# A four-layer hybrid kernel (state space scan, experts, attention, experts): start pieces in PSUM banks of their own, the front's work of the last chunk in another order, eps as the bias of ScalarE's root

## The edit

Four parts. (1) In `START`, the u pieces get banks 6, 7, 4 and 5, mixed 4 and 5, v 6 and 7, bT bank 0, turn 6 and 7, the pieces stand in another order, and the load of the exponential table with the decay rates is issued before v. (2) In the last chunk, the roots of the front go from step 111 to step 117 and stand in one row with silu of z (z's pieces earlier, silu at 117 instead of 121); both scalings of DVE go from steps 112 and 113 to 118; the normalising goes from step 116 on (two a step) to 121 on (three, three, three, three, two, two); the f pieces go two or three steps later; the drive of step 102 is made by ACT instead of DVE. (3) eps is a 128 x 1 tensor given to ACT's square root as bias, and the DVE additions go, in mamba, in both fronts and in attention. (4) In the expert layers the last group of lists is made before the first rows are transposed (in the first layer also ahead of ten of the weight turnings), DVE reads them before it scales the first rows, and `LATE` is 6 instead of 5.

```diff
-        MEASURE_AT, AGGREGATE_AT, ROOT_AT, SCALE_AT, NORMALISE_AT = FRONT + 1, FRONT + 9, FRONT + 15, FRONT + 16, FRONT + 20
+        MEASURE_AT, AGGREGATE_AT, SCALE_AT, NORMALISE_AT = FRONT + 1, FRONT + 9, FRONT + 22, FRONT + 25
+        LAST_SILU, BY_STEP = FRONT + 21, (0, 3, 6, 9, 12, 14, 16)
-        ACT_LATER = {"u": 2, "z": 3, "mixed": 2, "v": 3, "bT": 1, "turn": 2, "f": 3}
+        ACT_LATER = {"u": 2, "z": 3, "mixed": 2, "v": 3, "bT": 1, "turn": 2, "f": 2}
-        MAKERS = ('dddqqadpadaaadad', 'qdaaqaddaapppdaa')
+        MAKERS = ('dddqqadpadaaadad', 'qdaaqaddaapppdaa') * 3 + ('dddqqaapadaaadad', 'qdaaqaddaapppdaa')
-        F_AT = (25, 26, 27, 28)
+        F_AT, LAST_Z_AT = (27, 28, 29, 31), (15, 16, 17, 18)
         Z_AT, MIXED_AT, BT_AT = ((15, 18, 19, 22), (25, 25), 30)
-        START = [("u", 0, k, t, ()) for t in range(TB) for k in range(KB)]
-        START += [("mixed", 0, 0, t, ()) for t in range(TB)]
+        START = [("u", 0, 0, 0, ()), ("u", 0, 1, 0, ()), ("u", 0, 0, 1, ()), ("mixed", 0, 0, 0, ()),
+                 ("u", 0, 1, 1, ()), ("mixed", 0, 0, 1, ())]
+        START_BANK = {"u": (6, 7, 4, 5), "mixed": (4, 5), "v": (6, 7), "bT": (0,), "turn": (6, 7)}
             def std(first, end):
-                act.wait_ge(variance, end)
-                part = rstd[:, first * CT:end * CT]
-                act.activation(part, part, ACT.Sqrt).then_inc(std_done, 1)
+                act.wait_ge(dve_chain, 2 * CT * end + (1 if first else 0))
+                part = slice(first * CT, end * CT)
+                act.activation(rstd[:, part], moments[:, part, 1], ACT.Sqrt, bias=eps[:]).then_inc(std_done, 1)
-                if piece[:4] == ("v", 0, 0, TB - 1):
-                    act.preload_act_table_set("natural_log_exp_and_others")
-                    act.activation(decay_rate[:], decay_rate[:], ACT.Exp).then_inc(rate_exp, 1)
                 take(piece, number)
+                if piece[:4] == ("u", 0, KB - 1, TB - 1):
+                    act.preload_act_table_set("natural_log_exp_and_others")
+                    act.activation(decay_rate[:], decay_rate[:], ACT.Exp).then_inc(rate_exp, 1)
-                if n == ROOT_AT:
+                if n == LAST_SILU:
                     act.preload_act_table(ACT.Sqrt)
                     for q in range(2):
                         front["root"](act, q)
-                    act.preload_act_table_set("natural_log_exp_and_others")
-                if n % PERIOD == SILU:
+                if (n == LAST_SILU) if g + 1 == CHUNKS else (n % PERIOD == SILU):
                     silu(g)
-                    if n == SCALE_AT + q:
+                    if n == SCALE_AT:
                         front["scale"](dve, q)
         for i in range(QT * q, QT * (q + 1)):
             dve.bn_aggr(moments[:, i, :], stats[:, i, :]).then_inc(aggregated, 1)
-        dve.wait_ge(aggregated, QT * (q + 1))
-        dve.tensor_scalar(rstd[:, part(q)], moments[:, part(q), 1], LN_EPS, None,
-                          ALU.add).then_inc(variance, 1)
-    SCORES, LATE, MIDWAY = 4, 5, 6
+    SCORES, LATE, MIDWAY = 4, 6, 6
+        take_lists(3)
         scale_rows(0, 0)
-        take_lists(3)
+            for n in range(MIDWAY, MIDWAY + 4):
+                turn_weights(n)
+        lists(3)
+        if first_use:
+            for n in range(MIDWAY + 4, 2 * E):
                 turn_weights(n)
         turn_rows(0)
-        lists(3)
...
```

More of the change, by code:

```diff
@@ L202, in maker @@
         def maker(n):
[L203 removed]
+            return BY[MAKERS[n // NS][n % NS]]
         def made(n, *by):
@@ L221, in beside @@
             out += [("turn", g, 1, t, (TURN_AT[1],)) for t in range(TB)]
-            out += [("z", g, i // TB, i % TB, (Z_AT[i],)) for i in range(KB * TB)]
+            out += [("z", g, i // TB, i % TB, ((Z_AT if g + 1 < CHUNKS else LAST_Z_AT)[i],)) for i in range(KB * TB)]
             out += [("back", g, 0, t, (BACK_AT[0],)) for t in range(TB)]
@@ L250, in mamba @@
         BANK_OF, busy = [], [(-1, 0), (-1, 1)]
-        for kind, _, _, t, when in PIECES:
+        for kind, _, k, t, when in PIECES:
+            if not when:
+                BANK_OF.append(START_BANK[kind][t * KB + k if kind == "u" else t])
+                continue
             bank = t if kind in PAIRED else min(busy)[1]
-            busy[bank] = (when[-1] if when else -1, bank)
-            BANK_OF.append(bank)
+            busy[bank] = (when[-1], bank)
+            BANK_OF.append(PIECE + bank)
         FORMER = [max((m for m in range(n) if BANK_OF[m] == BANK_OF[n]), default=None)
@@ L606, in _ @@
                         drive_by_act(n + ahead, first, first + CT // 2)
+            for number, piece in enumerate(PIECES):
+                if piece[0] in ACT_LATER and piece[4] and piece[4][-1] + ACT_LATER[piece[0]] >= STEPS:
+                    take(piece, number)
             act.preload_act_table(ACT.Sqrt)
@@ L693, in _ @@
                                       ALU.mult).then_inc(rate_ready, 1)
-                    for g in range(TB + 1, BATCH * L // BANK):
+                    for g in range(2 * TB + 1, BATCH * L // BANK):
                         take_turned(g)
-                use(piece, number)
             dve.wait_ge(dt_ready, 1)
@@ L904, in _ @@
                 if kind == "bT":
-                    for g in range(TB + 1, BATCH * L // BANK):
+                    for g in range(3 * TB, BATCH * L // BANK):
                         turn(g)
@@ L918, in _ @@
                     unit(piece, number, i)
+                if (kind, k, t) == ("u", 1, 1):
+                    turn(TB + 1)
+                if (kind, t) == ("mixed", 1):
+                    turn(2 * TB)
+                if (kind, t) == ("v", 0):
+                    turn(2 * TB + 1)
+            pe.wait_ge(bT_ready, 1)
             def sum_state(n):
@@ L1721, in mixture, with attention @@
     return sync, gpsimd, scalar, vector, tensor, load
-def attention(nc, ctx, X, ident, room, front, x_loaded, wq, wk, wv, wo):
+def attention(nc, ctx, X, ident, eps, room, front, x_loaded, wq, wk, wv, wo):
     HD, DM = wq.shape
@@ L1874, in root @@
             part = slice(h * TB, (h + 1) * TB)
-            act.wait_ge(variance, h + 1)
-            act.activation(rstd[:, part], rstd[:, part], ACT.Sqrt).then_inc(std_done, 1)
+            act.wait_ge(chain, 2 * TB * (h + 1))
+            act.activation(rstd[:, part], moments[:, part, 1], ACT.Sqrt, bias=eps[:]).then_inc(std_done, 1)
         def normalise(first, end):
```

53 lines of the change are left out of this document (24 added, 29 removed).

## The program it belongs to

```python
x = x + mamba(layernorm(x))       # x: 2 x 2048 x 128, f32
x = x + experts(layernorm(x))
x = x + attention(layernorm(x))   # linear attention: Q, K, V, energy = K^T V, Q energy, wo
x = x + experts(layernorm(x))     # the same weights as the first time

def layernorm(x): return (x - mean(x)) / sqrt(var(x) + 1e-5)

def mamba(x):                     # 256 channels, 16 states
    u, z = split(x @ W_in); u = silu(conv4(u) + conv_b)
    low, B, C = split(u @ W_x); dt = softplus(low @ W_dt + b_dt)
    h[t] = exp(dt * A) * h[t-1] + dt * B[t] * u[t]       # A = -exp(A_log)
    return ((h * C).sum(states) + u * D) * silu(z) @ W_out

def experts(x):                   # 4096 tokens, 8 experts, each takes its 512 best tokens
    s = (tanh(x @ gate_w.T) + 1) / 2; top 512 tokens of each expert
    y = layernorm(rows) * gamma + beta
    return x + scatter_add((gelu(y @ fc1 + b1) @ fc2 + b2) * s)
```

## Baseline

| | |
|---|---|
| runs | 832.78, 832.06, 836.05 us |
| profiled execution | 831.78 us, of which the span of the profile is 830.0 us |
| mean granted clock of TensorE | 0.868 |
| busy | PE 621.2, DVE 569.7, ACT 504.8, POOL 605.9 us |

### Profiler output for the unedited kernel

One profiled execution on the slowest core, in us unless ns is written; L12 is line 12 of the kernel. 1 busy time (PEld: TensorE's weight loads), 2 busy tenths in 40 slices (PEclk: granted clock), 3 DMA queues, 4 the chain that ended last, 5 costly groups with the idle time before them and its releaser, 6 DMA issues. The chain is left out here.

```text
span 830.0 us, 11428 instructions
## 1 busy us (share of the span) xinstructions
PE 621.2 (75%) x3747; PEld 465.3 (56%) x3747; DVE 569.7 (69%) x1030; ACT 504.8 (61%) x1020; POOL 605.9 (73%) x427
## 2 busy tenths in 40 slices
PE   6767999799996999967778824999462871489842
PEld 4334766577674777746667713766342760367531
DVE  6357998989989898999998687423115669832210
ACT  2257999879899779997889366423112359222300
POOL 6019899999999999998899571778861026378875
PEclk8987999989998999989899955899885995589967
DMA  5044765745546475565453065523334004053332
GB/s 155 0 132 134 220 213 179 231 155 203 222 166 199 161 237 185 160 216 182 183 189 132 1 197 147 156 40 40 40 28 111 1 1 102 21 156 43 39 36 25
DMA packets 71131, 104.52 MB, mean 126 GB/s; under 512 B 15545, under 2 KB 49122, under 8 KB 71074
## 3 DMA queue, kind: packets, MB, share of 16 engines
q1 hardware_dynamic: 59122, 93.58, 35.3%
q0 software_dynamic: 11264, 8.66, 7.8%
q10 hardware_dynamic: 688, 1.57, 0.7%
HBM read 90.12 MB, written 13.63 MB: 125 GB/s over the span
## 5 line engine op out<-in xcount | busy, mean ns | idle before, releaser
L412 POOL TENSOR_TENSOR product<-state,c_all 128x1024 f32<-128x1024 f32 x128 | 301.9, 2401 | 19.8 <-DVE state L730 16.2
L934 PE MATMUL m_psum<-ident,product 128*128 128x128 f32 x1024 | 137.8, 280 | 10.0 <-POOL product L412 5.0
L934 PEld LDWEIGHTS m_psum<-ident,product 128*128 128x128 f32 x1024 | 118.5, 145 | 31.5 <-issue 14.3
L730 DVE TENSOR_TENSOR_SCAN state<-decay,carry,m_psum 128x1024 f32<-128x1024 f32 x56 | 129.5, 2336 | 5.3 <-issue 2.7
L545 ACT ACTIVATE decay<-dt,decay_rate 128x1024 f32<-128x1024 f32 x112 | 126.8, 1143 | 10.2 <-DVE state L730 8.3
L730 DVE TENSOR_TENSOR_SCAN state<-decay,m_psum 128x1024 f32<-128x1024 f32 x56 | 125.9, 2276 | 8.8 <-PE m_psum L958 3.4
L523 ACT ACTIVATE drive_T<-dtu_T,b_T 128x128 f32<-128x128 f32 x416 | 130.0, 394 | 0.9 <-PE m_psum L958 0.7
L1453 ACT ACTIVATE f_f_T<-f_psum,f_b_T 128x512 f32<-128x512 f32 x64 | 44.0, 688 | 136.2 <-PE f_psum L1712 136.2
L1394 POOL DMA_INDIRECT f_got<-f_table,f_tokens x64 | 65.4, 1021 | 56.8 <-DVE f_tokens L1563 41.0
L836 PE MATMUL m_psum<-xn_T,w_tap 128*128 128x512 f32 (+2 forms) x128 | 71.6, 673 | 21.6 <-DVE dt L677 16.0
L958 PE MATMUL m_psum<-ident,drive_T 128*128 128x128 f32 x544 | 74.0, 280 | 9.9 <-DVE state L730 9.6
(11 more groups left out here) (266 smaller groups left out, 1086.9 us busy)
## 6 DMA issues: line engine op xcount, KB each, us to landing
c_all<-cb_dram SPq DMA_DIRECT2D x128, 512.0 KB, 4.1
b_all<-cb_dram SPq DMA_DIRECT2D x16, 512.0 KB, 4.9
f_table<-f_rows SPq DMA_DIRECT2D x2, 2176.0 KB, 12.2
X<-in_L_attn_a_x SPq DMA_DIRECT2D x4, 512.0 KB, 7.3
f_w_raw<-in_L_ffn_fc2s SPq DMA_DIRECT2D x1, 2048.0 KB, 17.6
between<-f_f SPq DMA_DIRECT2D x1, 2048.0 KB, 9.2
X<-between SPq DMA_DIRECT2D x4, 512.0 KB, 6.1
out<-f_f SPq DMA_DIRECT2D x1, 2048.0 KB, 9.3
```

Source lines behind the costliest of these rows:

```text
L412: pool.tensor_tensor(product[:, n % RING, :], state[:, n % RING, :], c_all[:, n % RING, :], ALU.mult).then_inc(product_ready, 1)
L730: dve.tensor_tensor_scan(state[:, n % RING, :], flat(pair(n)) if alone else decay[:, n % RING, :], lone_drive[:, made(n, "lone") % LONES, ...
L934: last = pe.matmul(psum[:, Y + i // BT, i % BT * P:(i % BT + 1) * P], product[:, n % RING, i * P:(i + 1) * P], ident[:], start=(s == 0 and ...
```

## On the chip

New time over old: 0.9914, so faster.

The changed kernel takes 825.54 us (median of 8 runs, 824.63 to 827.81), the kernel before 832.15 (median of 8, 830.68 to 836.05). The ratio is 0.9914, with a 95% interval of 0.9892 to 0.9935: 0.9% faster, clear of no change. The forecast was 828.2 within 820 to 834. The profiled execution of the kernel after took 826.45, its span is 824.7, 5.3 less than before.

What follows compares the result with a forecast made beforehand. Bounds were taken as PE's chain of small matmuls before the loop, DVE in the last chunk and POOL at the expert layers' end; terms summed to -4.6 us, giving 827.2 profiled and 828.2 median, range 820 to 834.

Steps and rivals of the forecast that it cites:

- A: Start, before the loop: separate banks remove most of PE's waits from u to v, -11.3 us, ends -9.4 and -12.5.
- B: Last chunk: five pieces (step 102's drive, eps additions, ACT's burst, z, scalings), +5.0 us, between -7 and +7.
- C: End of mamba: one addition of eps goes behind it and two others beside work, -0.3 us.
- E: Lists of the first expert layer: the 0.81 scaling now comes behind DVE's readings, +0.8 us, ends 0 and +1.2.
- F: Attention and second front: additions of eps that lie partly on the path go, -0.8 us, ends -0.4 and -1.3.
- G: Lists of the second expert layer: DVE's readings ahead of the scaling delay the layer, +2.0 us, ends 0 and +2.8.
- rival 2: Last chunk: ACT's burst and the drive of step 102 are hidden, -7.3 us there, 815.9 in all; chance 0.08.
- rival 5: Last chunk: ACT becomes the bound of the whole chunk, +11.2 us, 839.4 in all; chance 0.05.
- Rival 1: Last chunk, step 118: the scalings don't wait for POOL, -3.2 us, 825.0 in all; chance 0.20.
- Rival 4: Start: PE stays at its slow pace although its stops are gone, +6.2 us, 834.4 in all; chance 0.08.
- Rival 3: Expert layers: making the lists first costs nothing in either layer, 825.4 us in all; chance 0.12.
- D: Search: LATE moves the weights' evacuations one step, 0 us, 0.81 either way.

Runs made afterwards that it cites:

- x1: Kernel after with the start's banks, order and table load place as before, eps still in ACT's root: 836.0 us, ratio 1.0031 to the kernel before.
- x3: Kernel after with the whole part on the last chunk undone, step 102's drive by DVE included, eps still in the root: 817.69 us, ratio 0.9804.
- x4: Kernel after with the order of the lists as before on both engines in both expert layers, LATE still 6: 822.2 us, ratio 0.9861.
- x12: Kernel after with the eight additions of eps in the two fronts on DVE again: 832.6 us, ratio 0.9983.
- x2: Kernel after with the drive of step 102 made by DVE again: 823.24 us, ratio 0.9879.
- x5: Kernel after with the part on the last chunk and the order of the lists both as before: 815.12 us, ratio 0.9787.
- x8: Kernel after with only DVE's order of the lists as before, PE still making the last lists first: 825.48 us, ratio 0.9919.
- x10: Kernel after with two more table loads inside ACT's burst at step 117: 829.68 us, ratio 0.9954.
- x11: Kernel after with the two scalings of the front at steps 118 and 119 instead of both at 118: 822.19 us (2 runs), ratio 0.9866.

## Afterwards

### Why the prediction was right, step by step

The direction and the size were right: -4.6 forecast, -5.3 in the profiled executions, -6.6 by the medians. The parts measured one at a time from the kernel after are -10.5 (start, x1), +7.9 (last chunk, x3), +3.3 (lists, x4) and -7.1 (eps of the fronts, x12): together -6.4, close to the whole. That the sum fits so well is in part luck: each median is uncertain by 2 us or more, x1's lies in the gap between 834.4 and 837.6, and x12's -7.1 holds 1.9 us in the last expert layer that may not be eps. The -4.6 was lucky as well: the terms of the stages were off by 0.6 to 1.7 us each, in both directions, and three stretches that moved by 1.0 to 2.2 us had no term.

| term | forecast | in the traces |
|---|---|---|
| A, start | -11.3 | -12.9 at scan 8 |
| chunks 0 to 2 | none | +2.2 |
| B, step 102 | +1.85 | +2.6 |
| B, two additions | -3.9 | -4.0 |
| B, burst | +6.2 | +6.6 |
| B, wait for z | -2.4 | -2.5 |
| B, scalings | +3.2 | -1.4 + 2.6 = +1.2 |
| B, behind scan 120 | none | -0.5 |
| B, sum | +5.0 | +3.3 |
| C, tail of the front | -0.3 | +0.7 |
| E, lists layer 1 | +0.8 | +1.8 |
| rest of expert layer 1 | none | +1.0 |
| F, attention and second front | -0.8 | -1.7 |
| G, lists layer 2 | +2.0 | +1.4 (up to +3.1 in other runs) |
| rest of expert layer 2 | none | -1.2 |

- **A** was right in its mechanism and 1.6 too small. Of the two waits that I left on the chain 0.98 and 0.54 remain, and v waits for nothing. The matmuls' own time fell by 4.1 us (u from 18.7 to 16.0, mixed from 5.3 to 3.9), where I had 3.0. Of the three groups of transposes that I charged at 1.8, one lies in the wait of mixed and the other two move PE's next matmul by 0.43 each. The low end of 9.4, by the landing of B, was no bound: I had the store only, and the load behind it got 2.9 shorter too. One slip stands in the description ahead of the prediction: before, not all pieces of START had bank 6; v and turn used 6 and 7 already. Mixed and u, which carry the gain, did share one.
- **Chunks 0 to 2** had no term, and they gave back 2.2. They have the same instructions. What differs is TensorE's granted clock, the last number but two in these rows. Windows view of the same 20 us, which in the kernel after lie 12.9 earlier, before and after:

```profile
160.00:180.00 20.00, 14.38 (x83) 9.96 (x82) 17.02 (x10) 14.31 (x28) 20.00 (x10) 0.83 0.46 159
```
```profile
147.10:167.10 20.00, 14.39 (x71) 9.79 (x70) 15.71 (x9) 12.93 (x27) 20.00 (x10) 0.74 0.44 162
```

  PE has stood idle for 5.6 us in both, does four matmuls of u (3.57 and 3.78 us), and then the same 16 transposing sums, here before and after:

```profile
171.29 1.91 PE L934 MATMUL m_psum<-ident,product 128*128 128x128 f32 x16
```
```profile
158.54 3.12 PE L949 MATMUL m_psum<-ident,product 128*128 128x128 f32 x16
```

  The windows of those sums show the clock at its upper level, 2.4 GHz, before, and largely at its lower one, 1.2 GHz, after:

```profile
171.30:173.20 1.90, 1.90 (x18) 1.90 (x17) 1.02 (x1) 0.57 (x1) 1.90 (x2) 1.00 0.75 252
```
```profile
158.50:161.70 3.20, 3.20 (x18) 3.15 (x17) 0.92 (x1) 0.47 (x1) 3.20 (x2) 0.61 0.48 160
```

  Behind them scan(37) waits 4.08 instead of 2.71. The edit isn't what sets this. Nine traces (after, x2, x3, x4, x5, x8, x10, x11, x12) have the same code up to step 96. From scan 8 to scan 96 x2, x8 and x11 take 268.5 to 268.6 us, as before (268.6), and the six others 270.7 to 271.2. The six lose it at different places: after, x10 and x12 mainly at steps 37 and 64, x3 and x4 mainly at 69 and 96, x5 mainly at 32 and 37. The granted clock goes with it: from scan 36 to 37 x2 takes 5.03 us at 0.89 and after 6.40 at 0.69, from scan 63 to 64 3.54 at 1.00 and 4.43 at 0.84, and from scan 95 to 96 x2 takes 3.48 at 1.00 and x3 4.49 at 0.79. So a single profile may or may not have some 2.2 us of slow clock in it.
- **B** failed in one term of the sum: I let both scalings at step 118 wait for POOL. The first started together with POOL's product (both at 424.26) and took 0.17, only the second waited (2.10), and x11 shows both short (0.17 and 0.43) when they are a step apart. My own terms for it add up to +3.0, not +3.2. The burst and the drive of step 102 were each right within 0.8, and x2 and x10 show that neither was hidden by DVE's queue; rival 2 falls (its -7.3 wrongly took the scalings off as well), and so does rival 5, since B is +3.3 and not above 14. What gave the 0.5 behind scan 120 wasn't traced.
- **Rival 1** was half right, by that one scaling. In these traces the wait that I took from the rule on the lock is there when the POOL instruction is already under way (0.92, 2.10 and 0.43, each to the end of POOL's). **Rival 4** falls: the u groups took 3.70 and 3.60 from the third on. **Rival 3** falls by x4: the lists cost 3.3.
- **E and G.** In layer 1 the exposed scaling was the right step, and I charged its 0.81 alone; from the transposes of the rows to the matrix layer PE lost 1.2, and the weight turnings took 0.5 more, which isn't explained. In layer 2 I had DVE's readings right; the price is 1.4 in this trace and up to 3.1 in others, by the clock of the first matrix layer. x8 puts each layer's cost on its engine.
- **C and F.** x12's trace has 1.0 of F's 1.7 back with eps by DVE in the second front. The rest of F, C's +0.7 and `LATE` (D, forecast 0) weren't tested by themselves.
